# Attention with scores computed twice: the maxima turned in mid-chunk, their transfers issued from ScalarE's queue

### What is the reference?

```python
q, k, v = proj(wq, bq), proj(wk, bk), proj(wv, bv)   # 16 heads of 16, chunks of T = 128 tokens
s_intra = einsum('bhctd,bhcsd->bhcts', q, k) * scale  # inside each chunk
intra   = einsum('bhcts,bhcsd->bhctd', softmax(s_intra), v)
s_inter = einsum('bhctd,bhjd->bhctj', q, k.mean(chunk)) * scale   # against the means of the chunks
inter   = einsum('bhctj,bhjd->bhctd', softmax(where(causal, s_inter, -inf)), v.mean(chunk))
out     = (intra + inter) @ wo.T + bo
```

### What was edited?

TensorE's and ScalarE's and VectorE's work of a chunk is put in another order, and the four transfers of the turned maxima are issued by ScalarE right after its copy, where SyncE issued them. The transposed maxima use another of the three turn banks.

```diff
-TURN_HEADS, TURN_INTER, TURN_OUT, TURN_SHIFT, TURN_PIECE = 0, 1, 0, 0, (2, 1, 2, 1)
+TURN_HEADS, TURN_INTER, TURN_OUT, TURN_SHIFT, TURN_PIECE = 0, 1, 0, 1, (2, 1, 2, 1)
 # SyncE: load_shift and its calls are removed
-            def load_shift(n):
-                b, j = n // TPB, n % TPB
-                sp.wait_ge(sem["mt_ready"], n + 1)
-                at_least(sp, sem["st_mm"], 4 * (n - 2 * TPB + 1))
-                for r in range(4):
-                    sp.dma_start(QE[b % 2][STACK + r:STACK + r + 1, :, j * P:(j + 1) * P].bitcast(F32),
-                                 MT[r * PAIRS:(r + 1) * PAIRS, :].bitcast(F32)).then_inc(sem["shift_loaded"], 16)
...
 # ScalarE
-            def shift(n):
+            def shift(n, j, s):
                 act.wait_ge(sem["mt_mm"], n + 1)
                 at_least(act, sem["shift_loaded"], 64 * n)
                 copy(MT[:], TB[TURN_SHIFT][0:4 * PAIRS, 0:P], "mt_ready")
+                act.wait_ge(sem["mt_ready"], n + 1)
+                for r in range(4):
+                    act.dma_start(QE[s][STACK + r:STACK + r + 1, :, j * P:(j + 1) * P].bitcast(F32),
+                                  MT[r * PAIRS:(r + 1) * PAIRS, :].bitcast(F32)).then_inc(sem["shift_loaded"], 16)
...
-                if nxt:
-                    probs(n + 1, r, 0)
-                    probs(n + 1, r, 1)
                 if not start:
                     heads_high(n - 1)
                 inter_turned(n)
+                if nxt:
+                    probs(n + 1, r, 0)
                 piece(0)
                 if nxt:
-                    probs(n + 1, r, 2)
+                    probs(n + 1, r, 1)
+                if far:
+                    shift(n + 2, (j + 2) % TPB, (1 - s if j >= TPB - 2 else s))
                 piece(1)
                 if nxt:
+                    probs(n + 1, r, 2)
+                piece(2)
+                if nxt:
                     probs(n + 1, r, 3)
+                piece(3)
                 if nxt:
                     inter(n + 1)
-                piece(2)
-                if far:
-                    shift(n + 2)
-                piece(3)
...
 # VectorE
                 if far:
-                    maximum(n + 2, 0)
-                    maximum(n + 2, 1)
+                    for k in range(4):
+                        maximum(n + 2, k)
                 if not start:
                     heads_low(n - 1)
                 if far:
-                    maximum(n + 2, 2)
+                    maximum_parts(n + 2)
                 piece(0)
...
                 piece(1)
-                if far:
-                    maximum(n + 2, 3)
-                    maximum_parts(n + 2)
                 if nxt:
                     inter(n + 1)
+                piece(2)
                 heads(n)
-                piece(2)
                 piece(3)
...
 # TensorE
+                if far:
+                    scores(n + 2, b2, j2, s2, 0)
+                    scores(n + 2, b2, j2, s2, 1)
+                products(n, b, j, s, 0)
+                if far:
+                    scores(n + 2, b2, j2, s2, 2)
+                products(n, b, j, s, 1)
+                if not start:
+                    heads_turn(n - 1)
+                if far:
+                    scores(n + 2, b2, j2, s2, 3)
+                inter_turn(n)
                 if nxt:
                     scores_turned(n + 1, j1, s1, 0)
-                products(n, b, j, s, 0)
-                if far:
-                    scores(n + 2, b2, j2, s2, 0)
-                if nxt:
-                    scores_turned(n + 1, j1, s1, 1)
-                if far:
-                    scores(n + 2, b2, j2, s2, 1)
-                if not start:
-                    heads_turn(n - 1)
-                inter_turn(n)
-                products(n, b, j, s, 1)
                 piece(0)
-                if far:
-                    scores(n + 2, b2, j2, s2, 2)
                 if not start:
                     output(n - 1)
                 if nxt:
-                    scores_turned(n + 1, j1, s1, 2)
+                    scores_turned(n + 1, j1, s1, 1)
                 inter_products(n, b, j, s)
+                if far:
+                    shift_turn(n + 2)
                 products(n, b, j, s, 2)
-                if far:
-                    scores(n + 2, b2, j2, s2, 3)
                 piece(1)
                 if nxt:
+                    scores_turned(n + 1, j1, s1, 2)
                     if j == TPB - 1:
                         pe.wait_ge(sem["km_ready"], DC * (b + 2))
                     inter_scores(n + 1, j1, s1)
+                piece(2)
+                if nxt:
                     scores_turned(n + 1, j1, s1, 3)
                 products(n, b, j, s, 3)
-                piece(2)
-                if far:
-                    shift_turn(n + 2)
                 piece(3)
...
-                    pending[TURN_INTER] = (sem["at_ready"], n0)
+                    pending[TURN_OUT] = (sem["y_ready"], n0 - 1)
```

More of the change, by code:

```diff
@@ L1266, in _ @@
             store_q(1)
-            for n in range(2):
-                load_shift(n)
             for n in range(NC):
                 b, j = n // TPB, n % TPB
-                if n + 2 < NC:
-                    load_shift(n + 2)
                 if j == 0:
@@ L1460, in _ @@
                 keys_high(1, g)
-            shift(0)
-            shift(1)
+            shift(0, 0, 0)
+            shift(1, 1, 0)
             for i in range(4):
```

### Where does the old version spend its time?

One profiled execution on the slowest core, in us unless ns is written; L12 is line 12 of the kernel. 1 busy time (PEld: TensorE's weight loads), 2 busy tenths in 40 slices (PEclk: granted clock), 3 DMA queues, 4 the chain that ended last, 5 costly groups with the idle time before them and its releaser, 6 DMA issues. The chain is left out here.

```text
span 2515.1 us, 36935 instructions
## 1 busy us (share of the span) xinstructions
PE 2184.6 (87%) x12660; PEld 1945.9 (77%) x12660; DVE 1450.2 (58%) x3005; ACT 784.3 (31%) x1354; POOL 459.3 (18%) x346
## 2 busy tenths in 40 slices
PE   6997999999999378787777878757997999999997
PEld 4876888888888267777776868756886888888886
DVE  6763777776775444433434433227764777677774
ACT  6332333333332122222222221116332333333332
POOL 0001233223222300100101001000010322322332
PEclk9998999999999656666666665558998999999999
DMA  7223444444442422313313312017124444444442
GB/s 244 48 30 83 115 123 115 112 115 122 109 113 56 114 66 53 87 33 85 80 39 71 86 38 70 16 48 217 25 35 104 116 113 119 117 112 110 126 112 34
DMA packets 152789, 226.96 MB, mean 90 GB/s; under 512 B 24625, under 2 KB 99953, under 8 KB 152433
## 3 DMA queue, kind: packets, MB, share of 16 engines
q1 hardware_dynamic: 119664, 182.68, 25.9%
q0 software_dynamic: 33024, 43.01, 10.1%
HBM read 170.06 MB, written 63.44 MB: 93 GB/s over the span
## 5 line engine op out<-in xcount | busy, mean ns | idle before, releaser
L115 PEld LDWEIGHTS f_e_o<-f_w_part,f_e_h_part 128*128 128x128 f32 x3072 | 405.4, 190 | 29.7 <-DVE f_e_h_part L384 8.8
L115 PE MATMUL f_e_o<-f_w_part,f_e_h_part 128*128 128x256 f32 x3072 | 414.0, 285 | 7.5 <-DVE f_e_h_part L384 7.5
L115 PE MATMUL f_e_g<-f_xth,f_w_part 128*128 128x512 f32 x1024 | 373.0, 405 | 21.2 <-PEq L141 21.2
L115 PE MATMUL f_e_u<-f_xth,f_w_part 128*128 128x512 f32 x1024 | 361.7, 394 | 0.0
L361 ACT ACTIVATE f_e_gelu<-f_e_g 128x512 f32<-128x512 f32 x256 | 153.9, 601 | 615.0 <-PE f_e_g L115 615.0
L368 DVE TENSOR_TENSOR f_e_h<-f_e_gelu,f_e_u 128x512 f32<-128x512 f32 x256 | 175.5, 685 | 259.4 <-ACT f_e_gelu L361 169.7
L994 DVE TENSOR_TENSOR f_w_part<-f_w_raw,f_w_part 128x768 fp32r<-128x768 f32 x248 | 236.2, 952 | 71.9 <-ACT f_w_part L953 71.8
L1533 DVE TENSOR_REDUCE at_minus_max<-at_scores 128x4 f32<-128x512 f32 x128 | 88.2, 692 | 313.4 <-PE at_scores L1740 313.4
L1757 PE MATMUL at_scores_t<-at_q_stack,at_k_stack 100*128 100x128 f32 x512 | 124.0, 386 | 156.9 <-DMA at_q_stack<-at_minus_max_t 154.1
L1757 PEld LDWEIGHTS at_scores_t<-at_q_stack,at_k_stack 100*128 100x128 f32 x512 | 112.6, 296 | 172.9 <-DMA at_q_stack<-at_minus_max_t 91.4
L115 PEld LDWEIGHTS f_e_g<-f_xth,f_w_part 128*128 128x128 f32 x1024 | 194.9, 190 | 58.5 <-issue 21.6
(11 more groups left out here) (212 smaller groups left out, 3402.8 us busy)
## 6 DMA issues: line engine op xcount, KB each, us to landing
f_w_raw<-in_expert_w SPq DMA_DIRECT2D x248, 384.0 KB, 3.1
at_q_stack<-q_rows SPq DMA_DIRECT2D x24, 512.0 KB, 8.5
at_k_stack<-k_rows SPq DMA_DIRECT2D x192, 64.0 KB, 5.7
table<-f_p_xn SPq DMA_DIRECT2D x16, 512.0 KB, 5.0
q_rows<-at_q_part SPq DMA_DIRECT2D x32, 256.0 KB, 2.6
k_rows<-at_k_part SPq DMA_DIRECT2D x32, 256.0 KB, 3.3
f_p_x<-in_x SPq DMA_DIRECT2D x8, 512.0 KB, 5.6
x_after_ffn<-f_s_y POOLq DMA_DIRECT2D x8, 512.0 KB, 6.2
```

Source lines behind the costliest of these rows:

```text
L115: ins = pe.matmul(out, lhs[a], rhs[b], start=first and n == 0, stop=last and n == 2, skip_group_check=True)
```

### How long did it take before?

| | before |
|---|---|
| median of 3 runs (lowest to highest) | 2516.7 us (2514.2 to 2517.28) |
| profiled execution: its own time / its span | 2516.85 us / 2515.1 us |
| busy over the span: TensorE (PE) / VectorE (DVE) / ScalarE (ACT) | 87% / 58% / 31% |
| mean granted TensorE clock, whole span | 0.852 |
| the same in 950 to 1450 us, inside the attention | 0.64 to 0.66 |

### What happened to the run time?

Run time went down by 6.2%.

The changed kernel takes 2361.39 us (median of 4 runs, 2352.27 to 2369.69); the kernel before, 2516.99 us (4 runs, 2514.2 to 2517.32). The ratio is 0.9383, with a 95% interval of 0.9348 to 0.9419: 155.6 us faster. The profiled execution took 2369.69 us, with a span of 2367.9 us, and is the slowest of the four. Its busy shares are TensorE 89%, VectorE 61%, ScalarE 33%, and the mean granted clock is 0.887.

What follows compares the result with a forecast made beforehand. TensorE was taken to bound the attention, busy 80 of 100 us, nearly all the rest one wait per chunk. 2517 - 154 (wait) + 75 (new waits) - 90 (clock) gave about 2345 us, range 2270 to 2425.

Steps and rivals of the forecast that it cites:

- a wait of 154 us: Attention, each chunk's opening product: TensorE's wait for the transferred maxima, 154.1 us over the attention, nearly all to go.
- 75 us of new waits: Attention chunks: waits for heads, first maximum and VectorE's norm replace the old wait, giving back about 75 us.
- 90 us of clock: TensorE in the attention: without the standstill about half the half-speed work runs at full speed, near 3 us per chunk.
- The step on what hides the transfers: Chunk's end to next: 7 us or more of TensorE work between early turn and product cover 6 us to arrival.
- 1.5 us per chunk: Chunk start: first products wait on the previous chunk's heads, third scores on the first maximum; an estimate including ScalarE's issuing.
- 4 us in six blocks for the norm: After a block's first chunk: VectorE still in the norm when the next has begun, some 4 us in six blocks.
- stretches of narrow products: TensorE in the attention: such stretches can still drop the clock, making the clock the widest term; no separate size.
- The issuing queue: ScalarE's issue of four transfers, 2.7 us on SyncE's queue, delays the third exponential; counted within 1.5 us per chunk.
- The strongest way to slower: Every chunk: VectorE's heads and norm and ScalarE's issuing hold TensorE over 5 us, clock stays half; near 2530 us; slower 0.06.

### Why was the prediction right?

The forecast was 2345 us, in a range of 2270 to 2425; 2361.39 us was measured. Its sum was a wait of 154 us that goes, 75 us of new waits that come, and 90 us of clock; added up exactly it gives 2348 us.

**The main cause of the gain.** The kernel before opened each chunk with a product that waited for a small transfer whose data had been made at the end of the chunk before; TensorE stood there 151.5 us in the loop. The changed kernel opens with products that don't need that transfer, and no wait for it is left in its loop. The wait alone, taken out of the old order by sending the transfers to an unread tile, brought the kernel from 2518.84 to 2338.66 us: more than the whole change, as 35 us of idle time were left in its loop against the changed kernel's 73.8.

**The step on what hides the transfers named more than was needed.** I argued from the turn of the maxima having moved to two thirds of the chunk and from the opening together. With the turn, its copy and its transfers put back at the chunk's end (and the turn in its old bank), the kernel took 2371.40 us, with 9.1 us of waiting for the transfers in the loop; the two intervals overlap (ratios 0.9382 to 0.9435 against 0.9348 to 0.9419). The opening does nearly all of it, and what the early turn adds, 10 us by the medians, is not clear of noise. The Trainium skill, in "DMA: Bandwidth & Descriptors", section "Rules for kernel authors", puts the rule as issuing early, computing, and waiting late. This case's trace agrees, with the weight on the late wait: with the opening changed and the turn still late, 9.1 us of the 151.5 us were left.

**The new waits came at nearly the forecast size.** I took 1.5 us per chunk for heads, first maximum and exponentials, and 4 us in six blocks for the norm, 75 us in all. The trace's loop has 33.2 us for the heads and 9.3 us for the exponentials, with small ones 45 us or 1.5 us per chunk, and for the norm five waits of 4.51 us, with a sixth ahead of the loop. One more wait, of 4.11 us, was not in my sum: VectorE stood still for a reason that the profile doesn't name. Outside these no wait for a maximum came. The idle time in the loop fell by 81.4 us, against 154 - 75 = 79. That this agrees so well is in part luck: 1.5 us was an estimate, and the wait that I hadn't foreseen makes up for the one ahead of the loop.

**The clock was the mis-sized term:** 90 us forecast, 73.6 us measured as less busy time. The reasoning was that without the standstill half of the slow work would run at full speed (2.4 GHz). With the wait taken out of the old order, busy time fell by 62 us, so the standstill matters there. But even then the granted clock rose only from 0.62 to 0.68, and over 60 us near the loop's end, in chunks without projections of later blocks, it stayed at 0.50 with TensorE busy 57.49 of 60 us. My step put the slow work down to the waits and named stretches of narrow products only as a doubt; the waits aren't all of it. The clock also falls in the new order where there is hardly a standstill. By stretches of 2 us, one chunk's start of the changed kernel:

```profile
1220.00:1222.00 2.00, 1.84 (x16) 1.84 (x16) 0.78 (x3) 2.00 (x5) 1.05 (x1) 1.00 0.06 18
1222.00:1224.00 2.00, 1.02 (x10) 0.84 (x8) 1.93 (x5) 0.27 (x1) 0.00 (x0) 0.97 0.47 138
1224.00:1226.00 2.00, 2.00 (x11) 2.00 (x11) 0.96 (x2) 0.00 (x0) 0.00 (x0) 0.50 0.39 80
1226.00:1228.00 2.00, 2.00 (x11) 2.00 (x12) 0.43 (x1) 0.39 (x1) 0.00 (x0) 0.50 0.93 332
1228.00:1230.00 2.00, 2.00 (x9) 1.81 (x8) 0.85 (x4) 1.20 (x2) 0.00 (x0) 0.50 1.05 403
1230.00:1232.00 2.00, 2.00 (x13) 1.72 (x11) 0.00 (x0) 0.59 (x1) 0.00 (x0) 0.82 0.04 14
```

```profile
1223.22 1.25 PE L1784 MATMUL at_heads_ps<-at_v,at_probs_t 128*128 128x17 f32 x8 [0.98 <-DVE at_heads L1566]
...
1224.88 1.72 PE L1784 MATMUL at_heads_ps<-at_v,at_probs_t 128*128 128x17 f32 x8
...
1228.93 2.44 PE L115 MATMUL at_turn<-at_xt_part,at_w_part 128*128 128x512 f32 x6
1231.21 0.87 PE L115 MATMUL at_turn<-at_w_part,at_heads_t 128*128 128x256 f32 x6
```

The clock falls here at about 1224 us, after a wait of 0.98 us, while eight products of 17 columns run. TensorE is then busy 2.00 of 2.00 us at half speed (1.2 GHz), until the wide projection at 1228.93 us, in whose course the clock is back, after some 7 us. In one chunk of the kernel before it fell without any wait ahead, with TensorE busy all the time and two groups of narrow products just before:

```profile
1222.00:1224.00 2.00, 2.00 (x15) 1.89 (x15) 0.72 (x4) 0.00 (x0) 0.00 (x0) 0.87 0.00 0
1224.00:1226.00 2.00, 2.00 (x10) 1.82 (x8) 1.61 (x5) 0.20 (x1) 0.00 (x0) 0.50 0.00 0
```

```profile
1221.18 1.01 PE L1794 MATMUL at_heads_ps<-at_v,at_probs_t 128*128 128x17 f32 x8
1222.04 0.48 PE L1740 MATMUL at_scores<-at_k_stack,at_q_stack 96*128 96x256 f32 x2
1222.36 0.97 PE L1720 MATMUL at_turn<-at_x_means,at_w_raw 128*128 128x32 f32 x8
1223.17 1.77 PE L1764 MATMUL at_inter_ps<-at_k_means_by_head,at_q 128*128 128x256 f32 x4
```

With TensorE held for some 4 us ahead of nearly every chunk of the new order, the kernel took 2481.00 us and busy time rose by only 27 us, so the order of the products has a gain of its own, with which I had not reckoned. The Trainium skill, in "TensorE: Matmul & The Clock Gate", section "HAM oscillation — how this bites in real kernels", describes a product loop that a wait for DMA sends back to the slow clock each time; this case's old order agrees with that, as 62 us of busy time went with the wait. The new order shows a slow stretch after a wait of only 0.98 us.

**The issuing queue** was in the forecast as a small cost, inside the 1.5 us. It costs something in the trace (four issues hold ScalarE's exponential for 2.6 us) and nothing that the time shows: with SyncE issuing again the kernel took 2352.46 us, a ratio of 0.9300 to 0.9383 against 0.9348 to 0.9419. The Trainium skill says in "DMA: Bandwidth & Descriptors", section "Issuing engines are not separate DMA queues", that starting transfers from several engines at once saves only the time it takes to issue them. These two times agree with that.

The strongest way to slower, new waits of over 5 us in every chunk and a clock that stays at half, did not come: all idle time left in the loop is 73.8 us in 31 chunks, 2.4 us each, and the clock rose to 0.71.

What stays open: how the 73.6 us of clock divide between standstill and order. In the old order the standstill accounts for 62 us, which leaves 12 us for the order; in the new one for 27 us, which leaves 47 us. Each figure is from one execution, and the new order's three kernels without a hold (as it is, with SyncE issuing, with the turn late) lay between 499 and 513 us of busy time, so the 12 us are not clear of noise. Which of the products let the clock fall was not tried.

### What carries over to other kernels?

Where a loop's body opens with a wait for a small transfer, look first for work that doesn't need the transfer and open with it; moving the issue earlier is the second lever, and here it was hardly needed. Reckon the waits that the old one had hidden (here for heads, maxima and exponentials, 69 us where 151.5 us went) before counting the gain. On TensorE, reckon the clock as well, but from rows with and without the standstill: in the old order removing it returned about half as much again in busy time (62 us of busy for 120 us of idle), and the order of wide and narrow products moves the same term.

### What did the hardware show beyond what I expected?

The clock fell to half after a wait as short as 0.98 us, and once after no wait at all (TensorE busy 2.00 of 2.00 us in both stretches, granted clock 0.87, then 0.50). After the short wait it came back only in the course of a wide projection, although TensorE had been busy without a gap for some 7 us. The effects of standstill and order on busy time don't add: old order with and without its wait 577 and 515 us, new order with a hold and without 530 and 503 us. Issuing one 4 KB transfer took about 0.65 us of an engine's queue, on ScalarE (2.61 us for four) as on SyncE (2.71 us for four before), and ScalarE's next exponential started only after the four, 2.81 us after the operation ahead of it.
